# Reordering the head of a fused attention and tree-network kernel: where two weight casts, four normalisations and a mask are placed

## The edit

VectorE normalises group 3 ahead of the cast of w_in, and takes that group's statistics one slot earlier. The cast of w_out goes from VectorE to ScalarE, between its copies of the transposed softmax of group 0 and the exponentials of group 1. GpSimd's powers of the decay and its eight mask steps go behind the four inverse roots of the second layer norm.

```diff
-MASK_PARTS = 2
@@ gpsimd
             for n, (hi, lo) in enumerate(((win_hi, win_lo), (wout_hi, wout_lo))):
-                pool.wait_ge(w_high, n + 1)
+                pool.wait_ge((w_high, wout_high)[n], 1)
                 nc.gpsimd.tensor_tensor(lo[:].rearrange("p t n -> p (t n)"), raw[:, n, :],
                                         hi[:].rearrange("p t n -> p (t n)").bitcast(F32),
                                         ALU.subtract).then_inc(w_low, 1)
+            def mask_step(n):
...
+            for g in range(GROUPS):
+                a_norm(GROUPS + g)
 
             pool.wait_ge(gam, 2)
             for n in range(1, BITS):
...
             pool.wait_ge(gam, BITS + 1)
             pool.wait_ge(bits_in, 16)
-            for g in range(GROUPS):
-
-                if g <= MASK_PARTS:
-                    for n in range(BITS * (g - 1) // MASK_PARTS if g else 0, BITS * g // MASK_PARTS):
-                        mask_step(n)
-                if g == MASK_PARTS:
-                    pool.wait_ge(mask_steps, BITS)
-                    nc.gpsimd.tensor_copy(mask[:, T:MW], mask[:, 0:MW - T]).then_inc(mask_ready, 1)
-                a_norm(GROUPS + g)
+            for n in range(BITS):
+                mask_step(n)
+            pool.wait_ge(mask_steps, BITS)
+            nc.gpsimd.tensor_copy(mask[:, T:MW], mask[:, 0:MW - T]).then_inc(mask_ready, 1)
@@ scalar, a_slot, behind the copies of ee and ahead of the exponentials
+                if slot == 3:
+
+                    act.wait_ge(wout_in, 16)
+                    nc.scalar.copy(wout_hi[:].rearrange("p t n -> p (t n)"), raw[:, 1, :]).then_inc(wout_high, 1)
@@ vector, a_slot, behind the maxima
                 if slot == 0:
                     a_stats_of(2, group(2), x_in[2], 16)
-                if slot == 2:
-                    a_stats_of(3, group(3), x_in[3], 16)
-                if slot in (2, 3):
-
-                    hi = (win_hi, wout_hi)[slot - 2]
-                    dve.wait_ge((win_in, wout_in)[slot - 2], 16)
-                    nc.vector.tensor_copy(hi[:].rearrange("p t n -> p (t n)"), raw[:, slot - 2, :]).then_inc(w_high, 1)
                 g = slot + 1
                 if g < GROUPS:
                     a_normalise(g, g, ln1_ready)
+                if slot == 1:
+                    a_stats_of(3, group(3), x_in[3], 16)
+                if slot == 2:
+
+                    dve.wait_ge(win_in, 16)
+                    nc.vector.tensor_copy(win_hi[:].rearrange("p t n -> p (t n)"), raw[:, 0, :]).then_inc(w_high, 1)
```

More of the change, by code:

```diff
@@ L162, in hybrid_kernel @@
         w_high = sem("w_high")
+        wout_high = sem("wout_high")
         w_low = sem("w_low")
@@ L273, in _ @@
                                         ALU.subtract).then_inc(w_low, 1)
[L275 to L282, removed]
             def mask_step(n):
@@ L294, in _ @@
             for g in range(GROUPS):
-                if g <= MASK_PARTS:
-                    for n in range(BITS * (g - 1) // MASK_PARTS if g else 0, BITS * g // MASK_PARTS):
-                        mask_step(n)
-                if g == MASK_PARTS:
-                    pool.wait_ge(mask_steps, BITS)
-                    nc.gpsimd.tensor_copy(mask[:, T:MW], mask[:, 0:MW - T]).then_inc(mask_ready, 1)
-                a_norm(GROUPS + g)
+                a_norm(GROUPS + g)
+            pool.wait_ge(gam, 2)
+            for n in range(1, BITS):
+                if n > 1:
+                    pool.wait_ge(gam, n + 1)
+                nc.gpsimd.tensor_tensor(gpow[:, n:n + 1], gpow[:, n - 1:n], gpow[:, n - 1:n],
+                                        ALU.mult).then_inc(gam, 1)
+            pool.wait_ge(gam, BITS + 1)
+            pool.wait_ge(bits_in, 16)
+            for n in range(BITS):
+                mask_step(n)
+            pool.wait_ge(mask_steps, BITS)
+            nc.gpsimd.tensor_copy(mask[:, T:MW], mask[:, 0:MW - T]).then_inc(mask_ready, 1)
             def rsqrt(n, i):
```

## The computation

```python
x = x + attn_a(layernorm(x))   # softmax attention, 8 batches of 256 tokens, width 128
x = x + ffn(layernorm(x))      # 8 binary trees of 255 nodes: a token keeps the nodes on its path
x = x + attn_b(layernorm(x))   # chunked linear recurrence with decay
x = x + ffn(layernorm(x))

def ffn(x):
    logits = x @ W_in.T + b_in
    # walk each tree from its root by the sign of the node's logit; dmap = 1 on the path
    return (silu(logits) * dmap) @ W_out.T

def attn_b(out):                # closed form used by the kernel: one decay mask for each pair of tokens
    reads = ((out_t . out_s-1) * gamma ** (distance)) summed over s < t, of out_s @ W_write.T
    return exp(log_alpha) * (reads @ W_read.T)
```

## Where the time went without the edit

| what | value |
|---|---|
| time before, median of 3 runs | 283.34 us (283.3 to 285.64) |
| span of the profiled execution, first to last instruction | 281.8 us |
| TensorE busy in it | 270.5 us (96%) |
| VectorE busy | 200.5 us (71%) |
| ScalarE busy | 179.5 us (64%) |
| GpSimd busy | 63.6 us (23%) |
| TensorE's mean granted clock, share of full speed | 0.985 |

### Profiler output for the unedited kernel

One profiled execution on the slowest core, in us unless ns is written; L12 is line 12 of the kernel. 1 busy time (PEld: TensorE's weight loads), 2 busy tenths in 40 slices (PEclk: granted clock), 3 DMA queues, 4 the chain that ended last, 5 costly groups with the idle time before them and its releaser, 6 DMA issues.

```text
span 281.8 us, 3888 instructions
## 1 busy us (share of the span) xinstructions
PE 270.5 (96%) x1223; PEld 200.2 (71%) x1240; DVE 200.5 (71%) x396; ACT 179.5 (64%) x272; POOL 63.6 (23%) x74
## 2 busy tenths in 40 slices
PE   8859999999999999999999999999999999999995
PEld 2537878777778777787777777787777777777773
DVE  4886598897578579857877579757866566656663
ACT  2446667677774766646764776646766777777681
POOL 4384599620031030400321030400200000000000
PEclk9995999999999999999999999999999999999998
DMA  7800000000000000000000000000010000001001
GB/s 226 362 1 2 1 0 0 2 0 1 0 1 2 0 0 0 0 0 0 0 0 0 0 0 0 0 0 0 2 37 1 2 17 20 0 0 37 0 0 37
DMA packets 5194, 5.31 MB, mean 19 GB/s; under 512 B 384, under 2 KB 4672, under 8 KB 4928
## 3 DMA queue, kind: packets, MB, share of 16 engines
q1 hardware_dynamic: 4672, 4.78, 4.9%
q10 hardware_dynamic: 512, 0.40, 0.5%
HBM read 4.14 MB, written 1.05 MB: 18 GB/s over the span
## 4 chain that ended last, share of the span: by engine, by line
PE 92%; DVE 5%; POOL 1%; issue 1%; ACT 1%; DVEq 0%; POOLq 0%
PE ps L804 32%; PE ps L772 11%; PE ps L773 11%; PE ps L774 10%; PE ps L800 10%; PE ps L684 4%; PE ps L710 2%; DVE lnt L470 2%; PE ps L752 2%; PE ps L701 1%; PE ps L857 1%; PE ps L840 1%; PE ps L848 1%; PE ps L735 1%; PE ps L725 1%
## 5 line engine op out<-in xcount | busy, mean ns | idle before, releaser
L397 ACT ACTIVATE act_buf<-ps,col_sb 128x512 f32<-128x512 f32 x128 | 81.2, 686 | 50.2 <-PE ps L800 30.8
L561 DVE TENSOR_TENSOR al<-act_buf,ah 128x1024 fp32r<-128x1024 f32 x63 | 79.4, 1260 | 19.2 <-ACT ah L409 19.1
L555 DVE TENSOR_SCALAR dec<-ps,col_sb 127x512 bf16<-127x512 f32 x64 | 47.9, 748 | 31.4 <-PE ps L774 29.4
L409 ACT CAST ah<-act_buf 128x1024 fp32r<-128x1024 f32 x63 | 66.0, 1048 | 2.0
L772 PE MATMUL ps<-xh,win_lo 128*128 (+1 forms) x128 | 62.5, 488 | 0.0
L804 PE MATMUL ps<-ah,wout_lo 128*128 128x512 f32 x128 | 52.3, 409 | 0.0
L773 PE MATMUL ps<-xl,win_hi 128*128 (+1 forms) x128 | 50.7, 396 | 0.0
L804 PE MATMUL ps<-ah,wout_hi 128*128 128x512 f32 x128 | 50.4, 394 | 0.0
L774 PE MATMUL ps<-xh,win_hi 128*128 (+1 forms) x128 | 50.4, 393 | 0.0
L804 PE MATMUL ps<-al,wout_hi 128*128 128x512 f32 x128 | 40.3, 394 | 0.0
L800 PE MATMUL ps<-dec,penalty 128*128 128x512 bf16 x111 | 34.8, 383 | 1.3
(11 more groups left out here) (99 smaller groups left out, 275.7 us busy)
## 6 DMA issues: line engine op xcount, KB each, us to landing
xs<-in_x SPq DMA_DIRECT2D x4, 256.0 KB, 4.6
act_buf<-in_w_in SPq DMA_DIRECT2D x1, 1024.0 KB, 7.5
act_buf<-in_w_out SPq DMA_DIRECT2D x1, 1024.0 KB, 9.4
out_tokens<-xs SPq DMA_DIRECT2D x3, 256.0 KB, 2.3
bits<-in_bits_c SPq DMA_DIRECT2D x1, 576.0 KB, 10.3
sq_sb<-in_squares ACTq DMA_DIRECT2D x1, 256.0 KB, 4.5
out_tokens<-xs SPq DMA_DIRECT2D x2, 128.0 KB, 1.9
qk_sb<-in_q_k ACTq DMA_DIRECT2D x1, 64.0 KB, 3.2
```

The lines of the kernel that those rows point to most:

```text
L397: nc.scalar.activation(act_buf[:, a, j, :], ps[2 * pair + j][:], ACT.Silu, bias=bias[:, 2 * t + j:2 * t + j + 1]).then_inc(acts_ready, 1)
L409: nc.scalar.copy(ah[:, a, :, :], act_buf[:, a, :, :]).then_inc(high_ready, 1)
L555: nc.vector.tensor_scalar(dec[0:INNER, t % DBUF, :], ps[2 * (t % PAIRS)][0:INNER, :], bias[0:INNER, 2 * t:2 * t + 1], 0.0, ALU.add, ALU.is ...
L561: nc.vector.tensor_tensor(al[:, a, :, :], act_buf[:, a, :, :], ah[:, a, :, :].bitcast(F32), ALU.subtract).then_inc(low_ready, 1)
```

## Expected

Rounds behind the first 41 us were taken as TensorE-bound. Blocked negations: 0.2 us won, about 2 lost, 0.6 won, some 1 us slower; unblocked: 283.3 - 6.0 = 277.3 us; predicted 284.0, range 276.8 to 285.8.

## Measured

Slower: a run takes 1.9% more time than it did.

| what | before | after |
|---|---|---|
| time, median | 283.65 us (283.3 to 285.64, 4 runs) | 288.83 us (288.54 to 289.99, 4 runs) |
| ratio, 95% interval | | 1.0188 (1.0159 to 1.0218) |
| span of the profiled execution | 281.8 us | 288.0 us (its own time 289.99 us) |
| end of round 0 (ScalarE's copy of the first tree output begins) | 75.05 us | 77.50 us |
| the same copy one round later | 105.47 us | 111.69 us |

The change made the kernel slower by 1.9%. The loss of the profiled execution, 6.2 us, is complete after round 1: 2.45 us are lost up to the end of round 0, 3.77 us in round 1, and nothing behind it.

What follows compares the result with a forecast made beforehand.

Steps and rivals of the forecast that it cites:

- only the first 41 us can change much: Whole kernel: only the head up to 41 us can change much; the rounds behind it are bound by TensorE.
- a disturbance of round 0: Round 0: moved mask steps disturb it; with negations blocked and a longer low clock, the strongest slower end, 286.5 us.
- the second block: Head: group 1's negations wait for back-to-back win_lo and wout_lo, to 21.3 and 25.9; some 1 us slower, a little likelier.
- 0.2 us won at the scores: Head, negations blocked: the scores of group 2 begin near 27.6 us instead of 27.8.
- 2 lost by the clock: Head, negations blocked: TensorE's clock falls after idling, scores of group 2 run at half speed, about 2 us lost.
- the mask's credit: Second layer norm: mask steps no longer beside it give back about 0.6 us, 1.72 against 1.1.
- The case without a block: Head: tiny operations aren't blocked, so the sum is 283.3 - 6.0 = 277.3 us; held a little less likely.
- the 5.4 forecast: Head, if nothing else blocked: scores of group 2 begin near 22.4 instead of 27.8 us, a gain of 5.4 us.

## Looking back

### Why the prediction was wrong

The prediction was 284.0 us, no clear change, with 285.8 as the upper end of its range; the kernel took 288.83.

**Main cause of the measured outcome.** Two parts of the change lose more than the third wins. Reordering VectorE alone took the kernel from 283.1 to 281.04 us. Adding the cast of w_out on ScalarE brought it to 285.45, 4.4 us worse: GpSimd's two subtractions then run back to back, and two small negations that TensorE needs wait behind them. Adding the mask steps behind GpSimd's roots brought it to 288.83, another 3.4 us: the root that round 1 needs waits behind the mask. The first of these losses the prediction had in its sum; the second it had booked as a gain.

**The step that failed: what the mask steps delay.** The prediction began with the statement that only the first 41 us can change much. It credited 0.6 us to the move of the mask steps, because the second layer norm would no longer be slowed, and kept a disturbance of round 0 only as a remote risk. The credit was real: that normalisation takes 1.11 instead of 1.72 us. But it looked only at what stood beside the mask steps and not at what stands behind them in GpSimd's queue: the root for round 1's layer norm. The powers and eight mask steps fill GpSimd from 66.1 to 87.1 us, round 1's variance is ready at 83.8, and TensorE waits 2.09 us for the normalised values (`r`); in the profiled execution it then works at clock 0.51 for about 3 us, and round 1 is 3.77 us longer (34.19 against 30.42). With the mask steps put back and all else of the change left, round 1 took 30.40 us and the kernel 285.45, 3.4 us less and within the range. The mask steps moved alone into the kernel before cost 2.6 us, with the same stall of 2.09 us; there the clock stayed at 1.00 behind it, and round 1 was 2.3 us longer.

**How the trace before could have shown it.** There GpSimd stands idle for 17.71 us between the last of the four roots, which ends at 63.74, and round 1's root, which begins at 81.44: this is the room that the mask steps were moved into.

```profile
62.73 1.01 POOL L264 TENSOR_TENSOR rstd<-veps,nhalf 128x4 f32<-128x4 f32 x1
81.44 1.18 POOL L306 TENSOR_TENSOR bve<-bmv,epst 128x4 f32<-128x4 f32 x1 [17.71 <-DVE bmv L574]
```

Where nothing disturbs it, a mask step takes 0.93 + 0.73 us; eight of them and 1.84 us of powers make 15.1 us, which would have fitted, though no run shows it. Among the trees, where VectorE subtracts two large SBUF operands in every step (`al`), `factor` took 1.89 us three times, the powers 2.71, and the block as a whole 20.9 us, 3.2 more than the room. Each of the three slow ones begins while such a subtraction runs and ends 0.8 us behind it: the last begins at 84.04 and ends at 85.93, where `al` ends at 85.14. That the steps are slower beside the trees stood in the trace before: one `factor` of 2.01 us and one `mask` of 1.56, where they ran into the first trees.

**The step that held: the second block.** The prediction gave the better chance to GpSimd's two subtractions running back to back, with the two small negations of group 1's maxima caught in them until 21.3 and 25.9 us, TensorE idle for 4 us, and its clock low behind that. Measured were negations of 3.31 and 3.83 us instead of 0.17, ending within 0.02 us of the subtractions, an idle TensorE for 3.80 us, and scores that took 2.96 us instead of 1.89. With the mask steps put back TensorE idled from 23.3 to 27.1 us, where 23.0 to 27.0 had been forecast. Making the negations on ScalarE, with all else of the change left as it was, took 7.9 us off the time (280.93 us). So the block ate all that the free normalisation won. The forecast itself rested on little: a negation of 0.21 us in the kernel before, 0.04 longer than a free one, that ended just behind a subtraction's end. Two others there, at 37.77 and 38.57 us beside mask steps, took 0.21 and 0.22.

Its size came near, in part by luck. 0.2 us won at the scores and 2 lost by the clock are 1.8 us lost without the mask's credit, and the kernel with the blocked head and the mask steps at their old place was 0.64% slower than before, 1.8 us of 283 (2.3 by the medians). But in its trace the scores began 0.2 us later and not earlier (27.98 against 27.80), and the low clock cost them 1.3 us and not 2 (3.15 against 1.89).

**The case without a block was too low, mostly by the same missed wait.** The prediction put it at 277.3 us, with the mask steps moved. With the negations on ScalarE and the mask steps moved the kernel took 280.93 us, and TensorE waited 2.09 us in round 1; with the mask steps put back as well it took 279.07. So the move of the mask steps lost 1.9 us where 0.6 were booked as won. The rest is the head, which won 4.1 us (283.18 to 279.07) and not the 5.4 forecast: the scores of group 2 began at 23.2 us instead of 22.4.

### What to carry to other kernels

When an instruction moves to a later place in an in-order queue, look at what stands behind the new place and when that is wanted, not only at what it leaves alone at the old one; and take the length of the moved work from a stretch with the same neighbours, since here it took 20.9 us where undisturbed steps sum to 15.1. A block between VectorE and GpSimd that is removed from one instruction can fall on the next one that meets the same GpSimd instruction: here a negation of two numbers per partition took 3.83 us, where the first normalisation of 128 had taken 4.5. The cure that worked was to take the small, urgent instruction to ScalarE, where it took 0.20 to 0.26 us beside the same subtractions: 7.9 us won.

### What the runs showed of the hardware that was not expected

**Not every GpSimd instruction holds VectorE to its end.** In the kernel before, the second layer norm's four normalisations ran beside a mask step. Timeline of VectorE for the first, the second and the last of the four, and of GpSimd:

```profile
35.42 0.50 DVE L470 TENSOR_SCALAR lnt<-xs,mv,rstd 128x128 f32<-128x128 f32 x1 [1.50 <-POOL rstd L264]
35.84 0.53 DVE L470 TENSOR_SCALAR lnt<-xs,mv,rstd 128x128 f32<-128x128 f32 x1
...
36.37 0.77 DVE L470 TENSOR_SCALAR lnt<-xs,mv,rstd 128x128 f32<-128x128 f32 x1
```

```profile
35.37 0.93 POOL L286 TENSOR_SCALAR factor<-bits,gpow 128x256 f32<-128x256 bf16 x1
36.38 0.68 POOL L291 TENSOR_TENSOR mask<-bits,factor 128x256 f32<-128x256 bf16 x1
```

The first three went through between 35.42 and 36.37, two of them slowed to 0.50 and 0.53 us where a free one takes 0.34, while `factor`, with one tensor operand, was running by the profile until 36.30. The fourth ended 0.08 us behind the end of `mask`, which has two. By the Trainium skill, page "SBUF — State Buffer", section "SBUF: two separate sides", whichever of the two engines starts first would hold the shared ports for the whole of its instruction; beside `factor` these rows differ, and they decide here. Whether the number of operands decides it, or the recorded span of `factor` is rough, was not tried.

**The clock at the start varies between executions of the same instructions.** In the changed kernel's profiled execution the clock rose early in the warm-up matmuls: the last four took 1.04 us and ended at 6.17, where those of the kernel before took 1.89 us and ended at 7.32. The statistics of x's second group, which wait for its transfer, began at 6.22 instead of 5.61. TensorE then idled 1.72 us for the first transposes, and the window from 10 to 15 us has clock 0.50, where the kernel before had no such wait and clock 1.00.

```profile
5.13 1.04 PE L752 MATMUL ps<-warm 128*128 128x512 bf16 x4
7.88 1.15 PE L684 MATMUL ps<-sq_sb,lnt 128*128 128x128 f32 x4 [1.72 <-DVE lnt L471]
```

Two other profiled executions show it too: the one with VectorE's order changed alone (idle 1.47 us, clock 0.50 from 10 to 15 us) and the one with the negations on ScalarE and the mask steps put back (idle 0.89 us, clock 0.76). Nothing in the change stands ahead of this point, so it is no part of the cause. But it puts up to 1.5 us of difference into a comparison of two single traces: the maxima of group 0 begin at 14.57 and 14.39 us in the two executions with clock 0.50, and at 13.04 with the mask steps put back. Whether it also makes the spread of one kernel's times was not traced.
